# Openings spread over steps in four phases, and the last layer's scores computed for two units at a time

### What is the reference?

```python
def _gqa_forward(hidden_state, encoder_hidden_state, encoder_attention_mask, Wq, bq, Wk, bk, Wv, bv, Wo, bo, gamma, beta):
...
    q = q.reshape(b, l, KVH, GROUPS, HD).transpose(0, 2, 3, 1, 4)
    k = k.reshape(b, s, KVH, HD).transpose(0, 2, 1, 3)
    v = v.reshape(b, s, KVH, HD).transpose(0, 2, 1, 3)
    scale = 1.0 / jnp.sqrt(jnp.asarray(HD, q.dtype))
    scores = jnp.einsum('bkgld,bksd->bkgls', q, k) * scale
    scores = scores + encoder_attention_mask[:, :, None, :, :]
    attn = jax.nn.softmax(scores, axis=-1)
    out = jnp.einsum('bkgls,bksd->bkgld', attn, v)
    out = out.transpose(0, 3, 1, 2, 4).reshape(b, l, H)
    out = out @ Wo + bo
    x = out + hidden_state
    mu = jnp.mean(x, axis=-1, keepdims=True)
    var = jnp.var(x, axis=-1, keepdims=True)
    return (x - mu) * jax.lax.rsqrt(var + EPS) * gamma + beta
```

### What was edited?

In layer 3 `psS` becomes two buffers of two banks, and at every second step TensorE computes the scores of two units, each from its own 32 rows of the array. `psO` and `psN` become one bank, and `psW` is one bank; the values of a quad wait for `normed` of the quad before instead of `o_out`. In layer 0 the opening of layer 1 does its statistics and its normalise one batch a step, its first split wholly on GpSimd, and its turned tiles, rounding and first q some steps later. In the MLP the next group's normalise and rounding come one and two tiles earlier, and GpSimd waits for the rounding before it adds the bias. In the wide phase the first four weight splits go from steps -3 to 0 to steps -1 and 0, and a bias subtraction goes to the end of the step.

```diff
--- before.py
+++ after.py
@@ -162,8 +162,8 @@
     opening = {-4: ("c", 0), -3: ("p0", 0), -2: ("p1", 0), -1: ("v", 0), 1: ("p2", 0), 3: ("p3", 0), 7: ("v", 1),
                9: ("c", 1)}
 
-    following_uses = {124: "k0", 126: "t0", 128: "t1", 131: "q0"}
-    NEXT_SPLIT, NEXT_STATS, NEXT_NORM, NEXT_ROUND = 112, 122, 124, 130
+    following_uses = {124: "k0", 130: "t0", 131: "t1", 134: "q0"}
+    NEXT_STATS, NEXT_NORM, NEXT_ROUND = 119, 126, 133
 
     def use_at(t):
 
@@ -324,8 +324,6 @@
                 use(s - 1)
                 if (s + 1) % PAIRS == 0 and 1 <= (s + 1) // PAIRS + 1 < BATCH:
                     split((s + 1) // PAIRS + 1)
-                if s == NEXT_SPLIT:
-                    following.act(act, "split")
                 if s == NEXT_ROUND:
                     following.act(act, "round")
                 u = s - LAG
@@ -414,10 +412,12 @@
                                       rden[:, n % NT].rearrange("p q (i a) -> p q i a", a=1)
                                       .to_broadcast([P, LB, 4, DH]), ALU.mult).then_inc(normed, 1)
                 use(s - 1)
-                if s == NEXT_STATS:
-                    following.dve(dve, "statistics")
-                if s == NEXT_NORM:
-                    following.dve(dve, "normalise")
+                if 0 <= s - NEXT_STATS < GROUP:
+                    following.dve(dve, "gather", s - NEXT_STATS)
+                if s == NEXT_STATS + GROUP:
+                    following.dve(dve, "aggregate")
+                if 0 <= s - NEXT_NORM < GROUP:
+                    following.dve(dve, "normalise", s - NEXT_NORM)
                 if s == NEXT_ROUND:
                     following.dve(dve, "round")
 
@@ -578,9 +578,15 @@
     def pool_setup(self, pool):
         pool.memset(self.power[:, :], -0.5).then_inc(self.s_power_set, 1)
 
+    def dve_gather(self, dve, b, x):
+        dve.bn_stats(self.stats[:, b], x(b)).then_inc(self.s_gathered, 1)
+
     def dve_statistics(self, dve, g, x):
         for b in range(GROUP):
-            dve.bn_stats(self.stats[:, b], x(b)).then_inc(self.s_gathered, 1)
+            self.dve_gather(dve, b, x)
+        self.dve_aggregate(dve, g)
+
+    def dve_aggregate(self, dve, g):
         for b in range(GROUP):
             dve.wait_ge(self.s_gathered, g * GROUP + b + 1)
             dve.sem_inc(self.s_gate, 1)
@@ -601,10 +607,13 @@
             for b in range(GROUP):
                 dve.tensor_copy(out[:, b], x(b)).then_inc(self.s_normed, 1)
             return
+        for b in range(GROUP):
+            self.dve_normalise_row(dve, g, b, x)
+
+    def dve_normalise_row(self, dve, g, b, x):
         dve.wait_ge(self.s_rooted, g + 1)
-        for b in range(GROUP):
-            dve.tensor_scalar(out[:, b], x(b), self.mean_var[:, b, 0:1], self.rstd[:, b:b + 1],
-                              ALU.subtract, ALU.mult).then_inc(self.s_normed, 1)
+        dve.tensor_scalar(self.xn[:, b], x(b), self.mean_var[:, b, 0:1], self.rstd[:, b:b + 1],
+                          ALU.subtract, ALU.mult).then_inc(self.s_normed, 1)
 
     def pe_turn_tile(self, pe, g, k, ps, ident):
         for b in range(GROUP):
@@ -710,7 +719,7 @@
             return G, r // GROUP, r // 2 % 2 * 2, r % 2
         return G, r // (2 * GROUP), r // 2 % GROUP, r % 2
 
-    opening = {"v0": 2, "v1": 3} if first else {}
+    opening = {"v0": 2, "v1": 3} if first else {"v0": 1}
 
     def use_group(t, name):
 
@@ -901,7 +910,7 @@
                 ins.then_inc(outp, 1)
 
         def bank(kind, n, G):
-            return psW[place[kind, n, G] % 2]
+            return psW[place[kind, n, G] % len(psW)]
 
         def act_split(act, k):
             act.wait_ge(w_in[k], 16)
@@ -942,10 +951,12 @@
             if what == "split":
                 for k in range(KT):
                     split(dve, k)
-            elif what == "statistics":
-                ln.dve_statistics(dve, 0, lambda b: x_row(0, b))
+            elif what == "gather":
+                ln.dve_gather(dve, ps, lambda b: x_row(0, b))
+            elif what == "aggregate":
+                ln.dve_aggregate(dve, 0)
             elif what == "normalise":
-                ln.dve_normalise(dve, 0, lambda b: x_row(0, b))
+                ln.dve_normalise_row(dve, 0, ps, lambda b: x_row(0, b))
             elif what == "round":
                 ln.dve_lo(dve, 0)
                 open_mask(dve, 0)
@@ -955,6 +966,8 @@
         def pool_opens(pool, what):
             if what == "split":
                 for k in range(KT):
+                    pool.wait_ge(w_in[k], 16)
+                    pool.tensor_copy(w[:, 0, k], w_raw[:, k]).then_inc(w_hi, 1)
                     split(pool, k)
             else:
                 ln.pool_setup(pool)
@@ -966,7 +979,7 @@
         def freed(pe, what):
             bank_free(pe, what[0], int(what[1]), 0)
 
-        following = yield Opening(sp_opens, act_opens, dve_opens, pool_opens, pe_opens, freed), psW
+        following = yield Opening(sp_opens, act_opens, dve_opens, pool_opens, pe_opens, freed), tuple(psW)
         following = following[0] if following else None
 
         rows = t.sb("rows", [P, NR])
@@ -985,11 +998,14 @@
             y_stat = t.sb("y_stat", [P, GROUP, 6])
             y_mean_var = t.sb("y_mean_var", [P, GROUP, 2])
             y_power, y_shifted, y_root = (t.sb(n, [P, GROUP]) for n in ("y_power", "y_shifted", "y_root"))
-        psS = t.banks("psS")
         psT = t.banks("psT")
-        psO, psN = t.bank("psO"), t.bank("psN")
         if first:
+            psS = [t.banks("psS")]
+            psO, psN = t.bank("psO"), t.bank("psN")
             psW += [t.bank(f"psW{i}") for i in range(2)]
+        else:
+            psS = [t.banks(f"psS{i}") for i in range(2)]
+            psO = psN = psW.pop()
         block = ctx.enter_context(nc.Block())
 
         @block.sync
@@ -1147,7 +1163,7 @@
                     dve.wait_ge(scored, s + 1)
                     if s >= RING:
                         dve.wait_ge(turned, s - RING + 1)
-                    dve.scalar_tensor_tensor(s_sb[:, s % RING].rearrange("p (h e) k -> p h (e k)", e=EACH), psS[:, :, :].rearrange("p i (a n) -> p (i a) n", a=WIDE), SCALE,
+                    dve.scalar_tensor_tensor(s_sb[:, s % RING].rearrange("p (h e) k -> p h (e k)", e=EACH), psS[s % len(psS)][:, :, :].rearrange("p i (a n) -> p (i a) n", a=WIDE), SCALE,
                                              mask[:, G % 2, b * P:(b + EACH) * P].rearrange("p (a n) -> p a n", a=1)
                                              .to_broadcast([P, 2 * WIDE, EACH * P]), ALU.mult, ALU.add).then_inc(masked, 1)
                 for kind, n, G in uses_at(s - 1):
@@ -1218,7 +1234,7 @@
         @block.tensor
         def _(pe):
             for s in STEPS:
-                if 0 <= s < UNITS:
+                if 0 <= s < UNITS and s % len(psS) == 0:
                     G, tile, b, half = unit(s)
                     pe.wait_ge(q_set, G * QT + tile + 1)
                     pe.wait_ge(k_set, (G * QT + tile + 1) * WIDE)
@@ -1226,19 +1242,22 @@
                         pe.wait_ge(masked, s)
                     for e in range(EACH):
                         at = slice((b + e) * P, (b + e + 1) * P)
-                        for i in range(2):
-                            slot = slice((2 * half + i) * 32, (2 * half + i + 1) * 32)
-                            out = psS[:, i].rearrange("p (a e k) -> p a e k", a=WIDE, e=EACH)
-                            ins = pe.matmul(out[:, :, e], q_t[slot, tile, at], k_t[slot, tile, b + e],
-                                            start=True, stop=True)
-                    ins.then_inc(scored, 1)
+                        for more in range(len(psS)):
+                            for i in range(2):
+                                part = 2 * (half + more) + i
+                                slot = slice(part * 32, (part + 1) * 32)
+                                out = psS[more][:, i].rearrange("p (a e k) -> p a e k", a=WIDE, e=EACH)
+                                ins = pe.matmul(out[:, :, e], q_t[slot, tile, at], k_t[slot, tile, b + e],
+                                                start=True, stop=True)
+                            if e == EACH - 1:
+                                ins.then_inc(scored, 1)
                 n = quad_at(s, VALUES)
                 if n is not None:
                     G, tile, b, _ = unit(2 * n)
                     pe.wait_ge(expd, 2 * n + 2)
                     pe.wait_ge(v_set, (G + 1) * NV_USES)
                     if n >= 1:
-                        pe.wait_ge(o_out, n)
+                        pe.wait_ge(o_out if first else normed, n)
                     if first:
                         for e in range(2):
                             for j in range(2):
@@ -1272,11 +1291,12 @@
                     ins.then_inc(o_turned, 1)
                 for kind, n, G in uses_at(s):
                     pos = place[kind, n, G]
-                    if pos >= 2:
```

(31 more changed lines are left out.)

### What did one profiled run look like?

One profiled execution on the slowest core, in us unless ns is written; L12 is line 12 of the kernel. 1 busy time (PEld: TensorE's weight loads), 2 busy tenths in 40 slices (PEclk: granted clock), 3 DMA queues, 4 the chain that ended last, 5 costly groups with the idle time before them and its releaser, 6 DMA issues. The chain is left out here.

```text
span 2005.1 us, 36071 instructions
## 1 busy us (share of the span) xinstructions
PE 1895.3 (95%) x13584; PEld 1530.8 (76%) x13584; DVE 1116.0 (56%) x1961; ACT 1155.8 (58%) x2489; POOL 806.2 (40%) x654
## 2 busy tenths in 40 slices
PE   7999988997989999999999999999999979999997
PEld 5666656776878888888888888888888868755554
DVE  6999997887543333334334333333333365378786
ACT  5888875554226665656565656656565553255452
POOL 1000013554125544545444444444454331255664
PEclk9999999999999999999999999999999999899998
DMA  3010002002023212122232222221210110100000
GB/s 98 26 48 25 25 12 98 24 1 86 1 95 114 83 55 95 54 75 74 75 106 74 74 94 76 74 74 53 95 61 35 43 44 1 35 27 22 17 11 22
DMA packets 34810, 110.36 MB, mean 55 GB/s; under 512 B 3536, under 2 KB 12752, under 8 KB 30032
## 3 DMA queue, kind: packets, MB, share of 16 engines
q1 hardware_dynamic: 34640, 108.05, 15.7%
HBM read 101.75 MB, written 6.29 MB: 54 GB/s over the span
## 5 line engine op out<-in xcount | busy, mean ns | idle before, releaser
L1841 ACT ACTIVATE l_probs<-l_psS,l_peak 128x129 f32<-128x129 f32 x512 | 181.4, 367 | 180.2 <-DVE l_peak L1904 179.6
L1056 POOL TENSOR_TENSOR l_s_sb<-l_s_sb,l_peak 128x1024 f32<-128x1024 f32 x96 | 182.8, 1904 | 156.0 <-DVE l_peak L1158 155.7
L1789 POOL TENSOR_TENSOR l_probs<-l_probs,l_rden 128x512 f32<-128x512 f32 x128 | 133.7, 1044 | 223.0 <-DVE l_rden L1907 222.6
L1934 DVE TENSOR_TENSOR l_v<-l_psW,l_vb 128x512 f32<-128x512 f32 x128 | 88.3, 690 | 174.7 <-PE l_psW L41 174.6
L1774 POOL TENSOR_TENSOR l_w_odd<-stage,l_w_odd 128x1024 fp32r<-128x1024 f32 x48 | 114.3, 2381 | 149.3 <-ACT l_w_odd L1817 149.3
L1900 DVE SCALAR_TENSOR_TENSOR l_attT<-l_psA,l_cols,l_attT 128x512 fp32r<-128x512 f32 x128 | 96.0, 750 | 134.0 <-ACT l_attT L1827 134.0
L1860 ACT ACTIVATE l_probsT<-l_psT 128x512 f32<-128x512 f32 x128 | 79.0, 617 | 155.3 <-PE l_psT L2026 155.3
L392 DVE TENSOR_REDUCE l_peak<-l_psS 128x4 f32<-128x1024 f32 x128 | 156.2, 1220 | 15.4 <-PE l_psS L501 14.3
L2057 PEld LDWEIGHTS l_psA<-l_probsT,l_v 128*128 128x128 f32 x1024 | 126.4, 191 | 38.5 <-ACT l_probsT L1860 35.7
L1150 DVE SCALAR_TENSOR_TENSOR l_s_sb<-l_psS,l_mask 128x1024 f32<-128x1024 f32 x96 | 117.2, 1221 | 69.2 <-PE l_psS L1232 68.5
L2057 PE MATMUL l_psA<-l_probsT,l_v 128*128 128x128 f32 x1024 | 143.8, 283 | 9.9 <-ACT l_probsT L1860 9.4
(11 more groups left out here) (190 smaller groups left out, 4725.3 us busy)
## 6 DMA issues: line engine op xcount, KB each, us to landing
stage<-in_l_qkv SPq DMA_DIRECT2D x32, 1536.0 KB, 6.2
l_cT<-ctxT SPq DMA_DIRECT2D x16, 1024.0 KB, 6.4
l_raw_o<-in_l_o SPq DMA_DIRECT2D x32, 512.0 KB, 3.6
ctxT<-l_cT SPq DMA_DIRECT2D x16, 256.0 KB, 2.0
stage<-in_m_w SPq DMA_DIRECT2D x4, 1024.0 KB, 8.7
l_c_raw<-in_ctx SPq DMA_DIRECT2D x16, 128.0 KB, 2.4
l_vb<-in_l_vrows SPq DMA_DIRECT2D x8, 256.0 KB, 5.1
X<-in_x SPq DMA_DIRECT2D x1, 1792.0 KB, 9.6
```

The costliest lines, as they stand in the source:

```text
L1056: pool.tensor_tensor(s_sb[:, s % RING], s_sb[:, s % RING], peak[:, s % RING].rearrange("p (n a) -> p n a", a=1) .to_broadcast([P, UNIT, P] ...
L1789: pool.tensor_tensor(p, p, rden[:, s % 2].rearrange("p (b a) -> p b a", a=1) .to_broadcast([P, GROUP, P]), ALU.mult).then_inc(normed, 1)
L1841: ins = act.activation(probs[:, s % 2, b], psS[:, b, 0:KEYS], ACT.Exp, bias=peak[:, s % 2, b:b + 1], accum_out=den[:, s % 2, b:b + 1])
```

### How long did it take before?

| | |
|---|---|
| median of 3 runs | 2011.07 us (1999.03 to 2011.36) |
| the profiled execution | 2006.87 us, span 2005.1 us |
| TensorE, VectorE, ScalarE, GpSimd busy over the span | 95%, 56%, 58%, 40% |
| 1850 to 1960 us (inside layer 3): PE, DVE, ACT, POOL busy | 106.48, 86.31, 55.16, 70.12 of 110 us |
| layer 3, one unit: mask (DVE), maximum (DVE), subtraction (POOL), exponential (ACT) | 1.22, 1.22, 1.90, 1.03 us |
| layer 3, one quad: reciprocal and multiply on DVE | 0.25 and 0.29 us |
| layer 3's masks idle on DVE until the scores came, in 1745 to 2006 us | 48.0 us in 42 waits |

### Faster or slower?

The edit saved 0.88% of the run time.

| | before | after |
|---|---|---|
| median | 2009.89 us (1997.78 to 2011.36, 12 runs) | 1990.09 us (1984.56 to 1995.42, 12 runs) |
| profiled execution, span | 2006.87, 2005.1 us | 1989.48, 1987.7 us |

The ratio is 0.9912 (95% interval 0.9895 to 0.9928): 0.9% less; the medians differ by 19.8 us.

What follows compares the result with a forecast made beforehand. The prediction took TensorE to bound the last layer before and a dependence ring to set its bare steps after. Terms of +10 and -7 gave about +3, less a little for the ring: 2012 us, range 1995 to 2025.

Steps and rivals of the forecast that it cites:

- the forecast of no change: Whole kernel: about +3 us, less a little for a ring hiding more than counted, 2012 us; within 1% given 0.71.
- 7 us for the openings: Before the last layer: wide phase -4 us, layer 0 with two copies off ScalarE -2, MLP's earlier roundings -1 at most.
- The last layer with its tail: Layer 3 to the end: about +7 us over four groups and about +3 us at the very end, +10 together.
- a ring of scores, mask, maximum, normalise, values and transposes: Layer 3, shared context bank: values wait for the previous quad's normalise, about 6.45 us a pair against 5.68.
- 61 us a group against 59.3, about +7 us over four: Layer 3: eight pairs 51.6 us, plus unhidden projections, 2.5 us excess and some 2 us of VectorE work per group.
- The tail: Very end of layer 3: one projection bank makes the second transposed tile and second output half wait, about +3 us.
- The MLP: MLP: the earlier roundings save 1 us at most.
- The wide phase's first splits: Start of layer 2: splits move behind first scores; ScalarE's 7.56 us and TensorE's 4.02 us waits go, -4 us.
- Layer 0's opening: Layer 0: spreading the openings and taking two copies off ScalarE, -2 us.

### Why the forecast of no change was wrong

**The measured outcome.** The kernel became 0.9% faster, ratio 0.9912, by three things of which no one is the whole. TensorE's wait at the second group of each MLP (3.85 us) is gone: the two MLPs are 6.4 us shorter in the trace, and with that part alone the kernel took 2002.52 us instead of 2010.69. The first scores of layer 2, the wide phase, come 4.2 us sooner after the MLP; this is read from the traces and was not run alone. Layer 3 is 10.3 us shorter from first to last mask and its tail 5.4 us longer; with that part alone the kernel took 1999.21 us instead of 2010.69 (0.9948). Everything but the last layer's part gave 2001.56 us (0.9955).

These medians hold a share of the clock. Of the 26 executions of the kernel before beside which the parts were run, the two whose granted clock averaged 0.987 and 0.988 took 2002.88 and 1998.88 us; with the last layer's part alone three executions at that clock took 1998.02 to 1999.07 us, and the six of the changed kernel at 0.987 to 0.990 took 1984.56 to 1989.48 us. So at like clock, by an estimate from these few executions, the whole change is worth about 13 us and the last layer's part about 2 of them; the larger part is the MLPs' and the wide phase's, as in the stages of the traces. The rest of the 19.8 us between the medians goes with the clock.

The forecast's 7 us for the openings (the first work of a phase, done inside the phase before, and the MLP's roundings) lies near the 9 us measured without the last layer's part. That is luck: one term was too large and another too small.

**The last layer with its tail was forecast at 10 us slower and is faster, by 11 us in the medians and about 2 us at like clock: the step that failed.** The layer itself was forecast at 7 us longer and is 7 us shorter at like clock. The mechanism was read rightly. At every second step TensorE now computes the scores of two units (a unit is 128 rows by 8 blocks of scores, two make a quad, 16 a group), and the context of a quad and its turned form share one PSUM bank. Since the values of a quad wait for the normalise of the quad before, a ring of scores, mask, maximum, normalise, values and transposes sets two units without projections at 6.37 us (forecast 6.45), against 5.68 before. What went wrong is the price of the group around it, and how it was compared. The term "61 us a group against 59.3, about +7 us over four" measured 59.7 against 60.9 in a full group at full clock, and 228.2 against 235.0 over the layer.

- The forecast set a full middle group of the changed kernel (61 us) against the mean of all groups before (59.3 us), and took the difference four times. The mean was itself too small: 63 masks have 62 distances between them, which gives 60.3 us a group and takes 4 of the 7 us away. And the first group has its opening done in the phase before, and the last has no next group to open. Like against like, first mask to first mask of the next group, before and after: 56.5 and 54.6 us for the first group, 60.7 and 59.5 for the second, 60.9 and 59.7 for the third. For the last group, to its last mask, it is 56.8 and 54.4. (The last two figures of before are from the run with only the MLP's order changed, whose last layer is the same code; in the kernel before they are 62.5 and 58.8 with a slow stretch in each.) A full group is thus 1.2 us shorter and not 1.7 longer, and four full groups overstated the changed layer: 228.2 us in the trace, not 244.
- Before, every projection lengthened TensorE's queue, the engine that set the step. With the paired scores the ring has room in which a projection costs nothing: two units with k take 6.37 us, the ring itself, against 7.17 before, and two units with v 7.33 against 8.39. With the scores computed one unit at a time and the banks still shared, the same pairs are back at 7.17 and 8.39, and the third group takes 63.54 us instead of 59.68 (60.88 before). So in that group the pairing pays 3.86 us and the shared banks cost 2.66, both at full clock.
- The rest came from the clock, which the forecast did not weigh. In five profiled executions with the old last layer its masks took 234.9 to 246.6 us, and this went with the mean granted clock over the layer. In the table the kernel is the one before with the MLP's order on VectorE changed and nothing else, with GpSimd's wait changed and nothing else, with both, or with the last layer's part and nothing else; or the changed one with the last layer as before, or whole:

| last layer | kernel | first to last mask | granted clock | PE busy |
|---|---|---|---|---|
| old | MLP's order alone | 235.0 us | 0.97 | 222.57 of 235 us |
| old | GpSimd's wait alone | 234.9 us | 0.97 | 223.56 of 236 us |
| old | before | 238.5 us | 0.95 | 227.66 of 239 us |
| old | MLP's part, both | 238.5 us | 0.95 | 227.55 of 239 us |
| old | changed, last layer as before | 246.6 us | 0.92 | 234.75 of 248 us |
| new | last layer alone | 227.4 us | 0.99 | 188.92 of 228 us |
| new | after | 228.2 us | 0.98 | 190.93 of 229 us |

At nearly the same clock the new layer is 7 us shorter (235.0 and 228.2). The further 3.5 and 11.6 us of the longer ones are stretches where the clock averaged 0.50 to 0.79 of full speed, between the levels of 1.2 and 2.4 GHz, with TensorE busy almost without a break; after the layer's first 30 us neither trace with the new layer has one until the last units are drained. The Trainium skill ("TensorE: Matmul & The Clock Gate", Part 1: The HAM clock gate) describes a two-level clock that a busy engine holds up and an idle one lets fall. These traces agree for one of the dips in this layer: in the kernel before the clock fell at 1965 us right behind 1.88 us of idling. They do not agree for the others: in the changed kernel with the last layer as before TensorE was busy in 7.98 and 7.83 of the 8 us ahead of the dips at 1788 and 1916 us, and in the kernel before in 7.84 of the 8 us ahead of the one at 1861. Where rule and measurement differ the measurement decides; what starts those dips stays open. The new layer, with more idling, sees fewer of them in two traces against five, and the whole-kernel clocks above point the same way. But with GpSimd's wait alone changed, which moved the MLPs by 1.1 us, the kernel's mean clock was 0.985 to 0.989 in six of ten executions too, against 0.978 to 0.984 in 18 of 19 of the kernel before; so that the paired scores raise the clock is not shown.

**The tail was forecast at 3 us and costs about 5.** From the last mask to the end took 25.8 us before and 31.2 us after (24.5 to 27.6 in the five traces with the old layer, 31.2 and 31.6 with the new one). Two waits are new, one for each second use of the one bank, and the clock added a part that was not counted. The timeline at the end of the changed kernel:

```profile
1970.93 0.66 PE L900 MATMUL l_psW<-ident,l_att 128*128 128x128 f32 x4 [1.56 <-DVE l_attT L847]
...
1973.24 2.90 PE L41 MATMUL l_psW<-l_w,l_attT 128*128 128x256 f32 x12 [1.66 <-DVE l_attT L847]
...
1976.92 2.93 PE L41 MATMUL l_psW<-l_w,l_attT 128*128 128x256 f32 x12 [0.78 <-DVE l_xb L853]
```

The second turned tile waits 1.56 us, the second half of the output 0.78 us. And each half's twelve products take 2.90 and 2.93 us, where the kernel before needed 4.33 us for all 24:

```profile
1992.94 4.33 PE L41 MATMUL l_psW<-l_w,l_attT 128*128 128x256 f32 x24 [1.88 <-DVE l_attT L838]
```

The granted clock from the last masks to the end is 0.82 before (1980 to 2005 us) and 0.74 after (1957 to 1987 us): TensorE now idles between more and shorter pieces, and runs them slower. The tail's 5.4 us take back most of the 7 us that the layer saves at like clock.

**The MLP was forecast at 1 us at most and gave 6.4 us in the changed kernel, 8.5 us alone.** This is the second step that failed, by size. The kernel before, at the start of the second group of the first MLP:

```profile
491.00 2.34 DVE L1439 TENSOR_TENSOR m_hT_odd<-full,m_hT_odd 128x512 fp32r<-128x512 f32 x2
491.63 4.31 POOL L1392 TENSOR_TENSOR m_xb<-X,m_rows 128x256 f32<-128x256 f32 x4
...
493.40 7.36 PE L41 MATMUL m_psH<-m_hT_odd,w_shared 128*128 128x512 f32 x24 [3.85 <-DVE m_hT_odd L1439]
```

and the changed one:

```profile
485.81 1.28 DVE L1461 TENSOR_TENSOR m_hT_odd<-full,m_hT_odd 128x512 fp32r<-128x512 f32 x2
...
488.39 4.31 PE L41 MATMUL m_psH<-m_hT_odd,w_shared 128*128 128x512 f32 x18
...
496.65 2.30 PE L621 MATMUL m_psW<-ident,xn 128*128 128x128 f32 x8 [1.96 <-DVE xn L615]
```

The second group's up products follow the first's with no down product between, since a group's down products come one group late. So TensorE stood still for 3.85 us until VectorE, two tiles of the first group further on, had made the rounded rest. From the third group on down products stand between two groups' up products; the forecast gave no row for its 1 us and did not name this place. The wait also costs clock: in the kernel before, the 24 products behind it took 7.36 us, at a granted clock of 0.79 over 494 to 502 us, where the first group's 24 took 5.69; in the six MLPs of the three traces with the old order they took 7.3 to 8.5 us. The change puts a wait of 1.96 us for the third group's normalised rows in its place, and the clock can fall behind that one (0.81 over 495 to 504 us after), which is why the changed kernel's first MLP took 31.9 us and not 30.4 as with the MLP's part alone, where the clock stayed at 1.00 from 485 to 505 us. Of the 4.3 us saved there 2.7 are waiting (TensorE idled 7.2 and 4.6 us in the stage) and 1.6 are TensorE's busy time at the higher clock (27.46 and 25.87 us).

With the order on VectorE changed alone, the two MLPs took 30.4 and 31.9 us from the first up to the first down product instead of 34.7 and 35.6; with GpSimd's wait changed alone 35.1 and 34.1. The order is the main cause. The collision with GpSimd is real and small: the same operation takes 1.21 us a tile with GpSimd's addition or subtraction beside it and 0.68 without. The Trainium skill ("GPSIMD Engine Reference", 1. Specifications) says that GpSimd shares its SBUF interfaces with VectorE, with contention where a VectorE instruction has two SBUF inputs. The trace agrees: this one reads `full` and `hT_odd`.

**The wide phase's first splits were forecast at 4 us and gave 4.2.** From the MLP's first down product to layer 2's first scores it is 89.4 us before and 85.2 after, and 89.4 to 89.7 in the five traces with the old order and 85.1 to 85.6 in the three with the new one. ScalarE's wait of 7.56 us for a weight load is gone, and three splits at the first step took nothing back: layer 2 itself took 1015.4 and 1013.0 us.

**Layer 0's opening was forecast at 2 us and gave nothing that stands out of the scatter.** Layer 1's first scores came at 319.0 us before and at 318.2 us after; at 316.9 to 319.0 in the five traces without it and at 318.1 to 318.7 in the three with it. It was not run alone.

### What carries over to other kernels?

Weigh a new dependence ring against the step that it replaces group by group: in steps with extra work on the bounding engine the ring hides it, in bare steps it costs, and first and last groups are lighter than the middle ones. Two row-sliced products that leave half the array's rows idle can be run with a second pair for nothing, if banks are to be had; the banks taken from elsewhere have a price of their own, here two thirds of the gain in a middle group at full clock. Before small moves in a software pipeline are called worthless, look at the one place where nothing covers a wait: here the second group, whose predecessor has no down product yet. And compare executions at like clock before a difference of medians is put down to one part: here a part whose median is 11 us lower is worth about 2 us at like clock.

### What did the runs show of the hardware?

Eight products of 32 rows by 512 columns in four row slots took 1.14 us, four in two slots 1.13 us. The Trainium skill ("TensorEngine Tiling (Array Packing)", Gotcha 1: PSUM Pressure) has different row tiles write to different PSUM banks; here the four slots write to the four banks of the two `psS` buffers. The granted clock fell to 0.68 on average over 16 us with TensorE busy in all 16.00 of them, in the same code that ran at 1.00 in its neighbouring stretches, and this moved one profiled execution's last layer by 8 us and more against another's.
